# A perceiver block on one core: attention mixes issued in pairs, the context load and its transposes at other slots, and some of ScalarE's work on VectorE

## Chip, cores and metric

The kernel runs on one core of one Trainium2 chip. The metric is the device time of one execution in microseconds (us), as a median over runs; lower is better.

## What is computed

Two batches of 128 query rows (E = 512) go through a cross-attention over 2048 context rows per batch, a self-attention block and a linear layer on values quantised to a 6-bit grid, each behind a layer norm and added to its input. All is float32. Cut to what matters here:

```python
def xattn(input, encoded, Wq, bq, Wkv, bkv, Wo, bo):       # H = 16 heads of D = 32
    q = heads(input @ Wq + bq)                             # 128 rows a batch
    k, v = heads(encoded @ Wkv + bkv)                      # 2048 rows a batch
    scores = einsum('bhqd,bhkd->bhqk', q, k) / sqrt(D)
    attn = softmax(scores, axis=2)                         # over the QUERIES, not the keys
    out = einsum('bhqk,bhkd->bhqd', attn, v)
    return merge(out) @ Wo + bo

x = x + xattn(layernorm(x), ctx_1024, ...)
x = x + self_attn(layernorm(x), ...)                       # 4 local heads, 12 causal linear heads
x = x + quantised(layernorm(x)) @ quantised(W).T + bias
```

Since the softmax runs over the queries, each context row has its own maximum and sum, and the context can be taken in stretches without rescaling anything.

## The kernel before

The context is cut into 8 units of 512 rows (4 per batch). A unit has 16 slots; a slot is one 128-row tile `t` of one group `m` of four heads, and four slots with the same `m` are a quarter (`q` counts quarters, 32 in all, `g` counts slots, 128 in all). Slots are numbered below within their unit, 0 to 15; 16, 17 and 18 are the first three of the next unit.

Each engine runs its own list, written out by hand as a loop over `g`, and the engines meet at semaphores:

- TensorE in slot `g`: the three score matmuls (`scores`, L828); every second slot a piece (`keys`, L756 to L758, or `values`, L766 to L768), which projects the context to 128 key columns or 128 value rows in 12 matmuls, as high times high, high times low and low times high parts; and at the last slot of a quarter `mix` (L835), the attention-weighted sum of the quarter before, 16 matmuls with 32-column weights (32 records). `PLAN` puts pieces of a unit's own keys (K2, K3) at slots 0 and 4, keys of the next unit (K0, K1) at slots 8 and 12, and values of the next unit (V0 to V3) at slots 2, 6, 10 and 14 (V0 of the unit after next thus stands at slot 18, in the next unit).
- VectorE in slot `g`: it drains the value piece of the slot before (`drain_V`, L1192), takes the negative maximum of the scores (`negmax`, L1382), then drains a key piece's low part (`drain_K`, L1179), and after that, by table, context work, the reciprocal of the sums (L1390), steps that quantise the linear layer's weight (`QUANT_IN`) and steps of the self-attention of batch 0, which lie between the slots of units 4 to 6.
- ScalarE in slot `g`: four exponentials (`exps`, L689), the high part of a key piece (`split_K`, L573), and by table context work and copies for batch 0.
- GpSimd scales a quarter's values by the reciprocal sums (`scale`, L493).
- SyncE issues the DMAs in order: `move_keys` copies a key piece's high part in six and its low part in two transfers to where the scores read it (L381, L386); `reload_raw` loads a unit's context, 1 MB in four transfers (L365); the rest are weights, each once, and copies of queries.

Context work for unit `u`, done during unit `u - 2`: VectorE transposes four chunks of the loaded context (`turn`, L1165), ScalarE takes the high part of each (`split_turned`, L565), VectorE the low part (`turned_low`, L1170). Before the first piece of that unit, V0, TensorE waits for all four low parts. In the kernel before there is one buffer `raw`; the chunks are turned at slots 6, 8, 10 and 12, the low parts follow two slots behind, and the load for the unit after is issued behind the last transpose. All of that lies a unit ahead of its use.

At the end, for batch 1, TensorE runs `ffn(0)`, then `keep_clock` with ten matmuls whose results nobody reads (dummies, L774), then `quant_T(1)` (L872), four transposes of what VectorE's last quantising step wrote (L1141), and `ffn(1)` (L1012).

Of the kernel before, what the change touches and what calls it, by code (L numbers as in the profile page):

```python
# [37 lines left out]
PLANES = 3  # L38
K_COPIES_FIRST, K_COPIES = 6, 8
# [36 lines left out]
TURN = {slot_of(u, 0, 6 + 2 * c): (c, u + 2) for u in range(UNITS - 2) for c in range(C)}  # L76
LOW_BEHIND = 2
# [11 lines left out]
QUANT_IN = (0, 1, 2, 3, 4, 5, 7, 9, 15)  # L89
QUANT_SLOTS = [g for g in range(3, 74) if g % SLOTS in QUANT_IN or g > 61][:QUANT_STEPS * C]  # L90

WEIGHT_TURN = (78, 80, 82, 83)
# [47 lines left out]
def perceiver_block(nc, x, ctx_in, xWq, xbq, xWkv, xbkv, xWo, xbo, aWq, aWk, aWv, aWo, abo, fW, fb, out):  # L140
    cx = ExitStack()
    with cx:
# [9 lines left out]
        raw = sb("raw", [P, UT, E])  # L152
# [12 lines left out]
        ex = sb("ex", [P, 2, UT, HG, TQ])  # L165
# [6 lines left out]
        bias_rows = sb("bias_rows", [P, 3, E])  # L172
# [37 lines left out]
        wkv_raw = ex_f.rearrange("p (c n) -> p c n", c=C)  # L210
# [6 lines left out]
        wo_sb = (over_q[:], raw[:])  # L217
# [62 lines left out]
        rows_loaded, abo_loaded, fw_loaded = (sem(n) for n in ("rows_loaded", "abo_loaded", "fw_loaded"))  # L280
# [30 lines left out]
        blocks_raw = raw[:].rearrange("p t (q r) -> p (t q) r", r=P)  # L311
        natural_raw = raw[:].rearrange("p t (m k) -> p t k m", k=C)
        chunk_raw = raw[:].rearrange("p t (q a k) -> p k (t q) a", k=C, a=D)
# [35 lines left out]
        def k_stage(m, u):  # L349

            if u == 0:
                return (k_hi[:, 0], k_hi[:, 1], k_lo[:], q1_lo[:].rearrange("p c q -> p (c q)"))[m]
            return k_hi[:, K_NUM["K", m, u] % 2]
# [4 lines left out]
        def _(sp):  # L358
            def reload_raw(u):
                if u == 1:  # L360
                    sp.wait_ge(piece, NUM["T", C - 1, 0] + 1)
                else:
                    sp.wait_ge(turned, turned_at(C - 1, u - 1))
                for i in range(HG):
                    sp.dma_start(blocks_raw[head_rows(i)], ctx_blocks[u % UNITS_PER_B, u // UNITS_PER_B, i]  # L365
                                 ).then_inc(ctx_loaded, 16)
# [4 lines left out]
            def move_keys(m, u):  # L371

                if u:
                    sp.wait_ge(scored, slot_of(u - 1, m, UT - 1) + 1)
                sp.wait_ge(hi, HI["K", m, u] + 1)
                stage = k_stage(m, u)
                for plane, first, rows in ((0, 0, slice(0, D)), (0, D, slice(0, D)),
                                           (1, 0, slice(D, 3 * D)), (1, 2 * D, slice(D, 3 * D)),
                                           (2, 2 * D, slice(3 * D, P)), (2, 3 * D, slice(3 * D, P))):
                    size = rows.stop - rows.start  # L380
                    sp.dma_start(kS[first:first + size, m, plane].bitcast(F32), stage[rows].bitcast(F32)  # L381
                                 ).then_inc(k_moved[m], 16)
                if u:
                    sp.wait_ge(drained, NUM["K", m, u] + 1)
                    for plane, first, rows in ((0, 2 * D, slice(0, 2 * D)), (2, 0, slice(2 * D, P))):
                        sp.dma_start(kS[first:first + 2 * D, m, plane].bitcast(F32), k_lo[rows].bitcast(F32)  # L386
                                     ).then_inc(k_moved[m], 16)
# [8 lines left out]
            sp.dma_start(raw[:], context(0)).then_inc(first_loaded, 16)  # L396
# [9 lines left out]
            for n, row in enumerate((xbkv[E:2 * E], xbo, fb)):  # L406
                sp.dma_start(bias_rows[:, n], row.partition_broadcast(P)).then_inc(rows_loaded, 16)
# [5 lines left out]
            reload_raw(2)  # L413
# [3 lines left out]
            for g in range(ALL_SLOTS):  # L417
                if g in PLAN and PLAN[g][0] == "K":
                    move_keys(*PLAN[g][1:])
                if g in TURN:  # L420
                    c, u = TURN[g]
                    if c == C - 1 and u + 1 < UNITS:
                        reload_raw(u + 1)
                    if c == C - 1 and u + 1 == UNITS:
                        sp.wait_ge(turned, turned_at(c, u))
                        sp.dma_start(wo_sb[1], weight(xWo)).then_inc(w_loaded["o", 1], 16)
# [24 lines left out]
            sp.wait_ge(piece, LAST_OF_WKV)  # L451
            for n, w, place in zip("qkv", (aWq, aWk, aWv), (aWq_sb, aWk_sb, aWv_sb)):
                sp.dma_start(place[1], weight(w)).then_inc(w_loaded[n, 1], 16)
            sp.wait_ge(done["final"], 1)
# [8 lines left out]
        def _(pool):  # L463
# [59 lines left out]
            for q in range(QUARTERS - 1):  # L523
                scale(q)
                if q == 0:
                    pool.wait_ge(xn_ready, B)
                    pool.wait_ge(rows_loaded, 16 * 3)
                    for b in range(B):
                        add_bias(1, b)
# [17 lines left out]
        def _(act):  # L547
# [15 lines left out]
            def split_turned(c, u):  # L563
                act.wait_ge(turned, turned_at(c, u))
# [118 lines left out]
            def exps(g):  # L683
                q, t = divmod(g, UT)
                act.wait_ge(maxed, g + 1)
                if t == 0 and q >= 2:
                    act.wait_ge(mixed, B + q - 1)
                for j in range(HG):
                    ins = nc.scalar.activation(ex[:, q % 2, t, j], score[t][:, j * TQ:(j + 1) * TQ], ACT.Exp,  # L689
# [3 lines left out]
            for g in range(ALL_SLOTS):  # L693
                exps(g)
                if g in PLAN and PLAN[g][0] == "K":
                    split_K(*PLAN[g][1:])
                if g in TURN:
                    split_turned(*TURN[g])
# [17 lines left out]
                if g == LOC_OUT:  # L716
                    loc_out(0)
                if g == GLOB_OUT:
                    glob_out(0)
# [21 lines left out]
        def _(pe):  # L741
# [262 lines left out]
            def ffn(part, groups):  # L1004
                b, bank, cols = ffn_parts[part]
                pe.wait_ge(done["quant_T_out"], b + 1)
                if b == 0:
                    nc.tensor.matmul(bank[:, cols], ident[:], bias_rows[:, 2, cols], start=True, stop=False)
# [11 lines left out]
            for g in range(ALL_SLOTS):  # L1020
# [11 lines left out]
                if t == UT - 1 and q:  # L1032
                    mix(q - 1)
# [62 lines left out]
            keep_clock(10, att[1], xt_filler)  # L1096
# [5 lines left out]
        def _(dve):  # L1102
# [57 lines left out]
            def turn(c, u):  # L1160
                if c == 0:
                    dve.wait_ge(ctx_loaded, 16 * HG * u)
                    if u >= 2:
                        dve.wait_ge(piece, max(NUM["K", C - 1, u - 2], NUM["V", UT - 1, u - 2]) + 1)
                nc.vector.transpose(ctx_turned[:, u % 2, c].rearrange("p (j d) -> p j d", d=D), chunk_raw[:, c]  # L1165
# [6 lines left out]

            def drain_K(m, u):
                dve.wait_ge(hi, HI["K", m, u] + 1)
                n, bank = K_NUM["K", m, u], bank_of["K", m, u]
                if u:
                    _, m1, u1 = K_ORDER[n - 1 if n > C else 2]
                    dve.wait_ge(k_moved[m1], k_moved_at(u1))
                    ins = nc.vector.scalar_tensor_tensor(k_lo[:], bank[:], bk_col[:, m:m + 1],  # L1179
# [44 lines left out]
            dve.wait_ge(rows_loaded, 16 * 3)  # L1224
# [151 lines left out]
            for g in range(ALL_SLOTS):  # L1376
# [9 lines left out]
                if g - LOW_BEHIND in TURN:  # L1386
                    turned_low(*TURN[g - LOW_BEHIND])
# [3 lines left out]
                if g in TURN:  # L1391
                    turn(*TURN[g])
# [21 lines left out]
                if g == KV_OUT:  # L1414
                    kv_out(0)

# [29 lines left out]
            nc.vector.tensor_tensor(xt[:, 1], self_bank[1][:], bias_rows[:, 2], ALU.add).then_inc(done["rows_kept"], 1)  # L1446
# [24 lines left out]
```

## Time and profile before

| what | value |
|---|---|
| device time, median of 3 runs | 344.73 us (343.72 to 346.34) |
| profiled execution, its own time | 343.61 us |
| its span, first to last instruction | 341.9 us |
| TensorE matmul busy | 332.0 us, 97% |
| VectorE, ScalarE, GpSimd busy | 254.6, 249.1, 49.2 us |
| TensorE clock granted, mean | 1.000 of full speed (the upper of its two levels, 2.4 GHz) |

How to read it: 1.7 us of the profiled time lie around the span. Matmuls are pipelined, so a busy TensorE is not one at its peak; the chain of waits (the work that ended last, followed back) tells how long the next matmul took to come, and is what sums are made from. Times in rows are us from the span's start.

### The profile page before, as it was taken

To read this page: it belongs to the slowest core of one execution; us is meant where nothing else is said; L and a number is where in the kernel's file an instruction comes from. 1 tells how busy PE (TensorE), PEld (TensorE's weight loads), DVE (VectorE), ACT (ScalarE), POOL (GpSimd) and SP (SyncE) were. 2 spreads that over 40 slices of the span, in tenths; PEclk is the share of its full clock that TensorE was granted. 3 is DMA by queue.
4 is the path that set the end of the run, shared out by engine and by line. 5 is a ranking of instruction groups with operands and counts; after the bars stand their busy time and mean duration, and the time that the engine had idled before them with its cause. 6 is when DMAs were issued, how large, how long until landed. Compare 5 with 4: busy or idle time off the path is not lost.

```text
span 341.9 us, 7427 instructions
## 1 busy us (share of the span) xinstructions
PE 332.0 (97%) x2576; PEld 265.3 (78%) x2576; DVE 254.6 (74%) x453; ACT 249.1 (73%) x1163; POOL 49.2 (14%) x60
## 2 busy tenths in 40 slices
PE   6999999999999999999999999999999999899896
PEld 6888788888888888888886788688788888635555
DVE  2969859975987797787868997578655755648892
ACT  3456479985998699877995699787899898944300
POOL 8000032111112012100120121111111111200000
PEclk9999999999999999999999999999999999999999
DMA  7997931496359634994396459583643444840001
GB/s 257 291 281 201 199 66 35 113 200 141 93 125 209 152 88 119 204 235 116 80 222 201 127 168 198 134 280 79 196 114 94 99 102 115 272 157 1 2 0 61
DMA packets 43814, 49.78 MB, mean 146 GB/s; under 512 B 5112, under 2 KB 25344, under 8 KB 43648
## 3 DMA queue, kind: packets, MB, share of 16 engines
q1 hardware_dynamic: 43760, 49.30, 56.7%
q8 instruction: 20, 0.33, 0.4%
q14 instruction: 18, 0.15, 0.2%
q10 hardware_dynamic: 16, 0.00, 0.0%
HBM read 23.60 MB, written 0.52 MB: 71 GB/s over the span
## 4 chain that ended last, share of the span: by engine, by line
PE 89%; DVE 4%; ACT 3%; DMA 2%; issue 1%; POOL 0%; SPq 0%
PE score L828 14%; PE att L835 9%; PE proj L766 8%; PE proj L768 8%; PE proj L767 8%; PE proj L758 8%; PE proj L757 8%; PE proj L756 8%; ACT ex L689 2%; PE score L802 2%; DMA raw<-in_ctx 2%; PE att L774 1%; PE proj L991 1%; PE score L1012 1%; PE att L1012 1%
## 5 line engine op out<-in xcount | busy, mean ns | idle before, releaser
L689 ACT ACTIVATE ex<-score,negmax 128x128 f32<-128x128 f32 x512 | 181.1, 392 | 41.2 <-DVE negmax L1382 40.8
L689 ACT ACTIVATION_READ_ACCUMULATOR ex<-score,negmax 128x1 f32 x512 | 118.6, 232 | 0.0
L1382 DVE TENSOR_REDUCE negmax<-score 128x4 f32<-128x512 f32 x128 | 85.9, 679 | 27.1 <-PE score L828 26.9
L493 POOL TENSOR_TENSOR vn<-v,rsums 128x512 f32<-128x512 f32 x31 | 33.9, 1095 | 230.9 <-DVE rsums L1390 230.9
L766 PE MATMUL proj<-wkv_hi,ctxT_hi 128*128 128x512 f32 (+1 forms) x144 | 53.5, 371 | 0.0
L768 PE MATMUL proj<-wkv_hi,ctxT_lo 128*128 128x512 f32 (+1 forms) x144 | 53.2, 369 | 0.0
L767 PE MATMUL proj<-wkv_lo,ctxT_hi 128*128 128x512 f32 (+1 forms) x144 | 53.1, 369 | 0.0
L758 PE MATMUL proj<-ctxT_hi,wkv_lo 128*128 128x512 f32 x120 | 47.5, 396 | 0.0
L756 PE MATMUL proj<-ctxT_hi,wkv_hi 128*128 128x512 f32 x120 | 47.5, 396 | 0.0
L757 PE MATMUL proj<-ctxT_lo,wkv_hi 128*128 128x512 f32 x120 | 47.5, 396 | 0.0
L835 PE MATMUL att<-ex,vn 128*32 128x128 f32 x1024 | 34.8, 276 | 0.8 <-POOL vn L493 0.8
L828 PE MATMUL score<-q1S,kS 128*128 128x256 f32 x192 | 35.0, 302 | 0.3 <-ACT ex L689 0.3
L828 PEld LDWEIGHTS score<-q1S,kS 128*128 128x128 f32 x192 | 27.5, 188 | 8.6 <-issue 6.2
L828 PEld LDWEIGHTS score<-q0S,kS 128*128 128x128 f32 x192 | 28.1, 188 | 6.5 <-issue 2.6
L828 PE MATMUL score<-q0S,kS 128*128 128x256 f32 x192 | 31.8, 288 | 0.5 <-ACT ex L689 0.5
L1179 DVE SCALAR_TENSOR_TENSOR k_lo<-proj,bk_col,k_hi 128x512 fp32r<-128x512 f32 x28 | 20.9, 748 | 15.1 <-DMA kS<-k_lo 9.6
L835 PEld LDWEIGHTS att<-ex,vn 128*32 128x32 f32 x1024 | 25.9, 109 | 6.6 <-DVE vn L1423 1.5
L768 PEld LDWEIGHTS proj<-wkv_hi,ctxT_lo 128*128 128x128 f32 x144 | 27.0, 188 | 5.1
L766 PEld LDWEIGHTS proj<-wkv_hi,ctxT_hi 128*128 128x128 f32 x144 | 27.0, 188 | 4.2 <-DVE v L1192 0.4
L767 PEld LDWEIGHTS proj<-wkv_lo,ctxT_hi 128*128 128x128 f32 x144 | 27.0, 188 | 3.9
L1165 DVE STREAM_TRANSPOSE ctx_turned<-raw 128x512 f32<-128x512 f32 x28 | 29.6, 1065 | 0.0
L758 PEld LDWEIGHTS proj<-ctxT_hi,wkv_lo 128*128 128x128 f32 x120 | 22.6, 188 | 5.4
(251 smaller groups left out, 416.0 us busy)
## 6 DMA issues: line engine op xcount, KB each, us to landing
kS<-k_hi SPq DMA_DIRECT2D x120, 64.0 KB, 2.1
kS<-k_hi SPq DMA_DIRECT2D x60, 128.0 KB, 2.4
kS<-k_lo SPq DMA_DIRECT2D x58, 128.0 KB, 2.3
raw<-in_ctx SPq DMA_DIRECT2D x28, 256.0 KB, 5.1
raw<-in_ctx SPq DMA_DIRECT2D x1, 1024.0 KB, 5.3
v<-in_L_xattn_Wq SPq DMA_DIRECT2D x1, 1024.0 KB, 9.4
ex<-in_L_xattn_Wkv SPq DMA_DIRECT2D x1, 1024.0 KB, 10.0
fw<-in_L_ffn_weight SPq DMA_DIRECT2D x4, 256.0 KB, 7.1
```

Of the source, the lines that this page charges most:

```text
L493: nc.gpsimd.tensor_tensor(vn[:, q % 2].rearrange("p t (j d) -> p t j d", j=HG), v[:, u % 2, :, m * P:(m + 1) * P].rearrange("p t (j d) -> ...
L689: ins = nc.scalar.activation(ex[:, q % 2, t, j], score[t][:, j * TQ:(j + 1) * TQ], ACT.Exp, bias=negmax[:, t, j:j + 1], accum_out=sums[:, ...
L756: nc.tensor.matmul(bank[:], wkv_hi[:, c, w], ctxT_hi[:, par, c], start=c == 0, stop=False)
L757: nc.tensor.matmul(bank[:], wkv_hi[:, c, w], ctxT_lo[:, par, c], start=False, stop=False)
L758: ins = nc.tensor.matmul(bank[:], wkv_lo[:, c, w], ctxT_hi[:, par, c], start=False, stop=c == C - 1)
L766: nc.tensor.matmul(bank[:, cols], ctxT_hi[:, par, c, k], wkv_hi[:, c, w], start=c == 0, stop=False)
L767: nc.tensor.matmul(bank[:, cols], ctxT_hi[:, par, c, k], wkv_lo[:, c, w], start=False, stop=False)
L768: ins = nc.tensor.matmul(bank[:, cols], ctxT_lo[:, par, c, k], wkv_hi[:, c, w], start=False, stop=c == C - 1)
L828: ins = nc.tensor.matmul(score[t][:, plane * TQ:(plane + 2) * TQ], kS[:, m, plane, k], qS[b][:, m, plane], start=plane == 0, stop=True, sk ...
L835: ins = nc.tensor.matmul(att[b][D * j:D * j + D, m * TQ:(m + 1) * TQ], vn[:, q % 2, t, j * D:(j + 1) * D], ex[:, q % 2, t, j], start=False ...
L1165: nc.vector.transpose(ctx_turned[:, u % 2, c].rearrange("p (j d) -> p j d", d=D), chunk_raw[:, c]).then_inc(turned, 1)
L1382: nc.vector.tensor_reduce(negmax[:, t], score[t][:].rearrange("p (j q) -> p j q", j=HG), AX.X, ALU.max, negate=True).then_inc(maxed, 1)
```

## The change

1. Mixes in pairs: up to quarter 28 `mix(q - 2)` and `mix(q - 1)` both stand at the last slot of an even quarter, and odd quarters have none. `ex` gets a third buffer for it.
2. Context: `raw` gets two buffers and shares its memory with `ctxT_hi`, so the load for unit `u + 2` may start only when the last piece of unit `u` has read `ctxT_hi`, which is K3 at slot 4. SyncE issues it at slot 5, behind the copies of K3. The four transposes stand at slots 11 and 12 (two each), the high parts at 13 and 14, the low parts at 15 and 16, and ScalarE waits for the fourth transpose before the first high part. Quantising steps move to other slots.
3. `k_lo` gets two buffers. `bias_rows` loses its third row; the last bias is loaded near the end.
4. VectorE takes the high parts of the last unit's keys (`last_high`) and the copies of the first batch's head outputs from ScalarE.
5. Six dummies in place of ten.

```diff
+EX = 3
+PAIRED = 28
...
-TURN = {slot_of(u, 0, 6 + 2 * c): (c, u + 2) for u in range(UNITS - 2) for c in range(C)}
-LOW_BEHIND = 2
+RELOAD, TURN = 5, {11: (0, 1), 12: (2, 3)}
+HIGH, LOW = {13: (0, 1), 14: (2, 3)}, {15: (0, 1), 16: (2, 3)}
...
-QUANT_IN = (0, 1, 2, 3, 4, 5, 7, 9, 15)
+QUANT_IN = (2, 3, 4, 5, 6, 7, 8, 10, 14)
...
-        raw = sb("raw", [P, UT, E])
+        with ExitStack() as until_turned:
+            raw = until_turned.enter_context(nc.sbuf_tensor("raw", [P, 2, UT, E], F32))
         ctxT_hi = sb("ctxT_hi", [P, 2, C, UK], F32R)
...
-        k_lo = sb("k_lo", [P, UK], F32R)
+        k_lo = sb("k_lo", [P, 2, UK], F32R)
...
+            def last_use(u):
+                return max(NUM["K", C - 1, u], NUM["V", UT - 1, u]) + 1
             def reload_raw(u):
...
-                    sp.wait_ge(turned, turned_at(C - 1, u - 1))
+                    sp.wait_ge(piece, last_use(u - 2))
...
             for g in range(ALL_SLOTS):
+                if g % SLOTS == RELOAD:
+                    u = g // SLOTS
+                    if u + 2 < UNITS:
+                        reload_raw(u + 2)
...
             def split_turned(c, u):
-                act.wait_ge(turned, turned_at(c, u))
+                act.wait_ge(turned, turned_at(C - 1, u))
...
                 if t == UT - 1 and q:
-                    mix(q - 1)
+                    if q <= PAIRED and q % 2 == 0:
+                        mix(q - 2)
+                    if q > PAIRED or q % 2 == 0:
+                        mix(q - 1)
...
-            keep_clock(10, att[1], xt_filler)
+            keep_clock(6, att[1], xt_filler)
...
             def turn(c, u):
                 if c == 0:
                     dve.wait_ge(ctx_loaded, 16 * HG * u)
-                    if u >= 2:
-                        dve.wait_ge(piece, max(NUM["K", C - 1, u - 2], NUM["V", UT - 1, u - 2]) + 1)
...
+            def last_high(m):
+                n, u = K_NUM["K", m, UNITS - 1], UNITS - 1
+                _, m2, u2 = K_ORDER[n - 2]
+                dve.wait_ge(k_moved[m2], k_moved_at(u2))
+                dve.wait_ge(piece, NUM["K", m, u] + 1)
+                nc.vector.tensor_scalar(k_stage(m, u), bank_of["K", m, u][:], bk_col[:, m:m + 1], None, ALU.add
+                                        ).then_inc(hi, 1)
...
                 if kind == "K":
                     drain_K(index, u)
-                if g - LOW_BEHIND in TURN:
-                    turned_low(*TURN[g - LOW_BEHIND])
+                for c, u in chunks_at(LOW, g):
+                    turned_low(c, u)
...
+                if g == LOC_OUT:
+                    dve.wait_ge(done["loc_done"], 1)
+                    nc.vector.tensor_copy(attnT[0][:, 0], loc_bank[0][:, 0:P]).then_inc(done["loc_out"], 1)
```

VectorE's list before, around slots 24 to 28 of the second unit, where the last two chunks are turned (`ctx_turned` is the transposed chunk, `ctxT_lo` its low part, `xn` and `small` belong to the quantising steps):

```order
L1170 TENSOR_TENSOR ctxT_lo<-ctx_turned,ctxT_hi 128x512
L1165 STREAM_TRANSPOSE ctx_turned<-raw 128x512
L1192 TENSOR_TENSOR v<-proj,bias_rows 128x512
L1382 TENSOR_REDUCE negmax<-score 128x4 x2
L1170 TENSOR_TENSOR ctxT_lo<-ctx_turned,ctxT_hi 128x512
L1390 RECIPROCAL rsums<-sums 128x16
L1165 STREAM_TRANSPOSE ctx_turned<-raw 128x512
```

VectorE's list now, slots 11 to 16 of the same unit, from the value drain of slot 11 to the last low part:

```order
L1221 TENSOR_TENSOR v<-proj,bias_rows 128x512
L1411 TENSOR_REDUCE negmax<-score 128x4
L1181 STREAM_TRANSPOSE ctx_turned<-raw 128x512 x2
L1411 TENSOR_REDUCE negmax<-score 128x4
L1419 RECIPROCAL rsums<-sums 128x16
L1181 STREAM_TRANSPOSE ctx_turned<-raw 128x512 x2
L1411 TENSOR_REDUCE negmax<-score 128x4
L1208 SCALAR_TENSOR_TENSOR k_lo<-proj,bk_col,k_hi 128x512
L1411 TENSOR_REDUCE negmax<-score 128x4
L1154 TENSOR_SCALAR xn<-xn 128x512
...
L1411 TENSOR_REDUCE negmax<-score 128x4
L1186 TENSOR_TENSOR ctxT_lo<-ctx_turned,ctxT_hi 128x512 x2
```

The dots leave out the drain of V3 (L1221), the maximum of slot 15 and the first two low parts. Two transposes moved ahead of the maximum of slot 12 and two ahead of that of slot 13, and the last low part stands behind the maximum of slot 16.

SyncE's list now, around slots 4 to 8 of the third unit (`kS` is where the scores read the keys, `raw` the loaded context):

```order
L397 DMA kS<-k_hi 32x512 x2
L397 DMA kS<-k_hi 64x512 x2
L397 DMA kS<-k_hi 32x512 x2
L402 DMA kS<-k_lo 64x512 x2
L407 DMA q1S<-q_lo 32x4x128
L381 DMA raw<-in_ctx 32x16x128 x4
L407 DMA q1S<-q_lo 32x4x128
L397 DMA kS<-k_hi 32x512 x2
```

The load of the context moved from behind the copies of K1 (slot 12) to behind those of K3 (slot 4), eight slots earlier in the unit but for a unit that is one nearer.

## Rows read from the trace of the kernel before

**Rows 1.** The page, part 4: shares of the chain that ended last, by engine.

```profile
PE 89%; DVE 4%; ACT 3%; DMA 2%; issue 1%; POOL 0%; SPq 0%
```

**Rows 2.** Waits of TensorE: who waited for whom, total, times, longest (us).

```profile
PE score L828 <- ACT ex L689: 0.9, 2, 0.5
```

**Rows 3.** Chain around one mix (start us, us, what); a piece between the dots.

```profile
98.64 0.35 PE score L828 x3
99.00 1.01 PE att L835 x32
100.01 0.55 PE score L828 x3
...
103.37 0.70 PE score L828 x6
```

**Rows 4.** Timeline, slot 4 of the fourth unit: scores, then the high part of K3.

```profile
141.07 0.62 PE L828 MATMUL score<-q0S,kS 128*128 128x256 f32 x3
...
144.60 0.69 ACT L573 ACTIVATE k_hi<-proj,bk_col 128x512 fp32r<-128x512 f32 x1 [0.56 <-PE proj L758]
```

**Rows 5.** Timeline of SyncE's queue: one key piece's copies, then a context load.

```profile
97.62 3.74 SPq L381 DMA_DIRECT2D kS<-k_hi  x6
101.41 1.24 SPq L386 DMA_DIRECT2D kS<-k_lo  x2
102.69 2.65 SPq L365 DMA_DIRECT2D raw<-in_ctx  x4
```

**Rows 6.** Line L365: landing of the loads from 102.7, then those from 135.3.

```profile
DMA to landing us min/median/max: 3.4/4.9/6.0
...
L365 SPq DMA_DIRECT2D raw<-in_ctx x4: 622/636/1907, 135.3 to 138.6; - x4
DMA to landing us min/median/max: 4.2/5.4/5.8
```

**Rows 7.** Timeline of VectorE: four transposes in a row; then operations back to back.

```profile
26.83 4.08 DVE L1165 STREAM_TRANSPOSE ctx_turned<-raw 128x512 f32<-128x512 f32 x4
...
164.73 0.75 DVE L1179 SCALAR_TENSOR_TENSOR k_lo<-proj,bk_col,k_hi 128x512 fp32r<-128x512 f32 x1 [0.23 <-ACT k_hi L573]
165.40 0.68 DVE L1382 TENSOR_REDUCE negmax<-score 128x4 f32<-128x512 f32 x1
166.00 0.68 DVE L1170 TENSOR_TENSOR ctxT_lo<-ctx_turned,ctxT_hi 128x512 fp32r<-128x512 f32 x1
...
170.05 0.25 DVE L1390 RECIPROCAL rsums<-sums 128x16 f32<-128x16 f32 x1 [0.38 <-ACT ex L689]
```

**Rows 8.** The page, part 6: the weight load that comes at unit 4's reload.

```profile
over_planes<-in_L_attn_Wq SPq DMA_DIRECT2D x1, 1024.0 KB, 6.2
```

**Rows 9.** Timeline around slots 13 to 15 of unit 5: a high part, lv's copy, dots.

```profile
238.40 0.68 ACT L565 ACTIVATE ctxT_hi<-ctx_turned 128x512 fp32r<-128x512 f32 x1
...
241.50 0.28 ACT L647 ACTIVATE xn<-att 128x128 f32<-128x128 f32 x1
...
242.96 1.12 PE L925 MATMUL att<-lk_blocks,xn 128*128 128x512 f32 x2
```

**Rows 10.** Timeline of the end: quantising steps, transposes, ffn(0), dummies, ffn(1).

```profile
323.70 0.69 DVE L1141 SCALAR_TENSOR_TENSOR xn<-fw,small 128x512 f32<-128x512 f32 x1
...
324.68 0.63 PE L872 MATMUL att<-ident,xn 128*128 128x128 f32 x4
...
326.00 1.12 PE L1008 MATMUL att<-bias_rows,ident 128*128 128x512 f32 x2 [0.69 <-ACT outT L680]
...
330.39 4.48 PE L774 MATMUL att<-wdT,ident 128*128 128x256 f32 x20
...
332.70 0.69 DVE L1141 SCALAR_TENSOR_TENSOR xn<-ex,small 128x512 f32<-128x512 f32 x1
...
334.71 0.39 PE L872 MATMUL proj<-ident,xn 128*128 128x128 f32 x2
...
335.57 3.72 PE L1012 MATMUL score<-wdT,outT 128*128 128x256 f32 x16 [0.23 <-ACT outT L680]
```

More of the change, by code:

```diff
@@ L73, with chunks_at @@
 PLAN = plan_pieces()
-TURN = {slot_of(u, 0, 6 + 2 * c): (c, u + 2) for u in range(UNITS - 2) for c in range(C)}
-LOW_BEHIND = 2
+RELOAD, TURN = 5, {11: (0, 1), 12: (2, 3)}
+HIGH, LOW = {13: (0, 1), 14: (2, 3)}, {15: (0, 1), 16: (2, 3)}
+LAST_TURN = SLOTS * (UNITS - 2)
+def chunks_at(table, g):
+    return [(c, g2 // SLOTS + 2) for g2 in (g // SLOTS * SLOTS, g // SLOTS * SLOTS - SLOTS)
+            if 0 <= g2 < LAST_TURN for c in table.get(g - g2, ())]
 PROLOGUE = ([("T", c, 0) for c in range(C)] + [("K", m, 0) for m in range(C)]
@@ L88 @@
 QUANT_STEPS = 11
-QUANT_IN = (0, 1, 2, 3, 4, 5, 7, 9, 15)
-QUANT_SLOTS = [g for g in range(3, 74) if g % SLOTS in QUANT_IN or g > 61][:QUANT_STEPS * C]
-WEIGHT_TURN = (78, 80, 82, 83)
+QUANT_IN = (2, 3, 4, 5, 6, 7, 8, 10, 14)
+QUANT_SLOTS = [g for g in range(3, 74) if g % SLOTS in QUANT_IN or g > 64][:QUANT_STEPS * C]
+WEIGHT_TURN = (78, 81, 82, 83)
 QUANT_AT = {g: divmod(n, QUANT_STEPS) for n, g in enumerate(QUANT_SLOTS)}
@@ L310, in perceiver_block @@
         ctx_blocks = ctx_in.rearrange("b (n d j) (i r) -> n b i d j r", n=UNITS_PER_B, d=D, i=HG)
-        blocks_raw = raw[:].rearrange("p t (q r) -> p (t q) r", r=P)
-        natural_raw = raw[:].rearrange("p t (m k) -> p t k m", k=C)
-        chunk_raw = raw[:].rearrange("p t (q a k) -> p k (t q) a", k=C, a=D)
+        blocks_raw = [raw[:, par].rearrange("p t (q r) -> p (t q) r", r=P) for par in range(2)]
+        natural_raw = raw[:, 1].rearrange("p t (m k) -> p t k m", k=C)
+        chunk_raw = [raw[:, par].rearrange("p t (q a k) -> p k (t q) a", k=C, a=D) for par in range(2)]
         fW_blocks = fW.rearrange("(d j) (i r) -> i j d r", j=D, i=HG)
@@ L385, in move_keys @@
                     for plane, first, rows in ((0, 2 * D, slice(0, 2 * D)), (2, 0, slice(2 * D, P))):
-                        sp.dma_start(kS[first:first + 2 * D, m, plane].bitcast(F32), k_lo[rows].bitcast(F32)
+                        sp.dma_start(kS[first:first + 2 * D, m, plane].bitcast(F32), k_lo[rows, K_NUM["K", m, u] % 2].bitcast(F32)
                                      ).then_inc(k_moved[m], 16)
@@ L395, in _ @@
             load_wkv(0, slice(0, P))
-            sp.dma_start(raw[:], context(0)).then_inc(first_loaded, 16)
+            sp.dma_start(raw[:, 1], context(0)).then_inc(first_loaded, 16)
             load_wkv(1, slice(P, 2 * P))
@@ L405, in _ @@
             move_keys(1, 0)
-            for n, row in enumerate((xbkv[E:2 * E], xbo, fb)):
+            for n, row in enumerate((xbkv[E:2 * E], xbo)):
                 sp.dma_start(bias_rows[:, n], row.partition_broadcast(P)).then_inc(rows_loaded, 16)
@@ L417, in _ @@
             for g in range(ALL_SLOTS):
+                if g % SLOTS == RELOAD:
+                    u = g // SLOTS
+                    if u + 2 < UNITS:
+                        reload_raw(u + 2)
+                    elif u + 2 == UNITS:
+                        sp.wait_ge(piece, last_use(u))
+                        sp.dma_start(wo_sb[1], weight(xWo)).then_inc(w_loaded["o", 1], 16)
                 if g in PLAN and PLAN[g][0] == "K":
                     move_keys(*PLAN[g][1:])
[L420 to L426, printed above, removed]
                 if g in QUERIES_MOVE:
@@ L453, in _ @@
                 sp.dma_start(place[1], weight(w)).then_inc(w_loaded[n, 1], 16)
+            sp.wait_ge(drained, len(ORDER))
+            sp.dma_start(bias_rows[:, 0], fb.partition_broadcast(P)).then_inc(fb_loaded, 16)
             sp.wait_ge(done["final"], 1)
@@ L694, in _ @@
                 exps(g)
-                if g in PLAN and PLAN[g][0] == "K":
+                if g in PLAN and PLAN[g][0] == "K" and PLAN[g][2] < UNITS - 1:
                     split_K(*PLAN[g][1:])
-                if g in TURN:
-                    split_turned(*TURN[g])
+                for c, u in chunks_at(HIGH, g):
+                    split_turned(c, u)
                 if g == NORM_T_OUT:
@@ L1007, in ffn @@
                 if b == 0:
-                    nc.tensor.matmul(bank[:, cols], ident[:], bias_rows[:, 2, cols], start=True, stop=False)
+                    pe.wait_ge(fb_loaded, 16)
+                    nc.tensor.matmul(bank[:, cols], ident[:], bias_rows[:, 0, cols], start=True, stop=False)
                 for c in groups:
@@ L1162, in turn @@
                     dve.wait_ge(ctx_loaded, 16 * HG * u)
[L1163 to L1165 removed]
+                nc.vector.transpose(ctx_turned[:, u % 2, c].rearrange("p (j d) -> p j d", d=D), chunk_raw[u % 2][:, c]
                                     ).then_inc(turned, 1)
@@ L1390, in _ @@
                     nc.vector.reciprocal(rsums[:, (q - 1) % 2], sums[:, (q - 1) % 2]).then_inc(summed, 1)
-                if g in TURN:
-                    turn(*TURN[g])
+                for c, u in chunks_at(TURN, g):
+                    turn(c, u)
                 if g in WEIGHT_TURN:
@@ L1415, in _ @@
                     kv_out(0)
+                if g == LOC_OUT:
+                    dve.wait_ge(done["loc_done"], 1)
+                    nc.vector.tensor_copy(attnT[0][:, 0], loc_bank[0][:, 0:P]).then_inc(done["loc_out"], 1)
+                if g == GLOB_OUT:
+                    dve.wait_ge(done["glob_done"], 1)
+                    dve.wait_ge(done["attn_zero"], 2)
+                    nc.vector.tensor_copy(attnT[0][:, 1:, HALF:],
+                                          glob_bank[0][:, 0:GG * HALF].rearrange("p (m n) -> p m n", m=GG)
+                                          ).then_inc(done["glob_out"], 1)
             rows_1(C - 2)
@@ L1445, in _ @@
             late_half(done["quant_T_half"], done["quant_T_late"])
-            nc.vector.tensor_tensor(xt[:, 1], self_bank[1][:], bias_rows[:, 2], ALU.add).then_inc(done["rows_kept"], 1)
+            dve.wait_ge(fb_loaded, 16)
+            nc.vector.tensor_tensor(xt[:, 1], self_bank[1][:], bias_rows[:, 0], ALU.add).then_inc(done["rows_kept"], 1)
             for part in range(len(ffn_parts)):
```

40 lines of the change are left out of this document (19 added, 21 removed).

## Prediction

> **What bounds the kernel now.** I read the page first: TensorE is busy 97% of the span (the table above) and carries 89% of the chain [rows 1], so the time is TensorE's list plus what it waits. Then its waits: for the exponentials it waited 0.9 us in all, twice [rows 2]; through the eight units it meets no other wait of a size. Whatever VectorE, ScalarE and the DMAs do there is hidden as long as it is in time. So two questions decide: what goes from TensorE's list, and whether what was hidden is still in time.
>
> The chain around one mix [rows 3] gives TensorE's prices: scores 0.35 us a slot (0.70 for two), a mix 1.01, the scores right behind a mix 0.55, a piece 2.81 (from 100.56 to 103.37). A quarter is 1.01 + 0.55 + 0.35 + 0.70 + 2 x 2.81 = 8.23, a unit 32.9.
>
> **Pairs of mixes.** The scores behind a mix cost 0.20 us more than others [rows 3]; ahead of a mix the row shows 0.35, nothing extra. Mixes 0 to 27 become 14 pairs, so 14 of these seams go: 14 x 0.20 = 2.8 us less. Bounds: 0 if the second mix of a pair costs a start of its own, 14 x 0.25 = 3.5 if it also streams a little better. I take 2.8.
>
> **The context's new path.** This is the edit that decides. I follow one unit in the steady part (units 1 to 3) from t = 0, the start of slot 4, where TensorE begins with the scores and then K3.
>
> - K3's high part is ready at 144.60 + 0.69 - 141.07 = 4.2 [rows 4].
> - SyncE's eight copies of a key piece take 102.69 - 97.62 = 5.1 [rows 5]; the load is issued behind them, at 9.3. (In the kernel before it also stood behind eight copies, but a whole unit ahead of its use.)
> - From its first issue to its last landing the load takes 8.0: the fourth is issued 2.0 after the first [rows 5] and lands 6.0 later [rows 6]. The load at 135.3 took 138.6 + 5.8 - 135.3 = 9.1 [rows 6]. I take 8.0 and keep 7.5 (an estimate: half a microsecond off for a quieter moment) to 9.1. The context is there at 17.3.
> - VectorE comes to the first transpose at slot 11. TensorE reaches slot 11 after seven slots' scores and four pieces, 0.55 + 6 x 0.35 + 4 x 2.81 = 13.9; then VectorE has the drain and the maximum, so it would be there at about 15.2 and now waits some 2 us for the load. In its list everything later stands behind that wait.
> - From 17.3 VectorE has: four transposes 4.1 [rows 7]; the maxima of slots 12 to 16, the drain of V3 and four low parts, ten operations at 0.60 (from start to start, 165.40 to 166.00), 6.0; the key drain 0.67 (164.73 to 165.40); the reciprocal 0.2 (0.25 less the overlap); a quantising step of 0.4 to 0.6, taken as 0.5. Sum 11.5, and 0.1 until the last result is written: the fourth low part is done at 28.9.
> - A result of VectorE reaches TensorE's next matmul 0.3 later (323.70 + 0.69 to 324.68 [rows 10]), so V0 can begin at 29.2.
> - TensorE without that wait: slots 4 to 11 with their scores and pieces to the end of slot 11's scores, 0.55 + 7 x 0.35 + 4 x 2.81 = 14.2; a pair of mixes 2.0; slots 12 to 15 with K1 and V3, 0.55 + 3 x 0.35 + 2 x 2.81 = 7.2; scores of slots 16, 17 and 18 and K2, 1.05 + 2.81 = 3.9. That is 27.3.
>
> So TensorE would wait 29.2 - 27.3 = 1.9 us at V0, say 2.0, in each of units 1 to 3: 6.0 us. With 7.5 or 9.1 for the load it is 1.4 to 3.0 a unit. Nothing can hide it: TensorE's list behind V0 is the critical one, and the delay repeats, since the next unit's K3 starts later by as much. ScalarE's high parts at slots 13 and 14 stand behind the same wait and come close to being last; if they are, the wait grows.
>
> Even if the load came early a smaller wait would stay, by the order alone: from the end of V3 VectorE has the drain, two maxima and four low parts, 7 x 0.60 + 0.1 + 0.3 = 4.6 [rows 7, 10], while TensorE needs 0.70 + 2.81 + 0.70 = 4.2 to reach V0. That is 0.4 us. Unit 0's load is issued some ten slots' work ahead of its use, so there I count 0.4.
>
> Unit 4: SyncE issues the attention's query weights, 1 MB, right ahead of the reload; alone that load took 6.2 us [rows 8], so the context lands later by up to about 5. TensorE has more in this unit (two parts of a projection, transposes, a product) that gives most of it back; one of these, the transposes, itself waits for a norm that stands behind the late transposes on VectorE. Bounds 0 to 3; I take 1.7.
>
> Unit 5: at slot 15 the mix goes from ahead of `dots`, 1.01 earlier for it, and two high parts of 0.65 (start to next start about that [rows 9]) now stand ahead of lv's copy on ScalarE. Before, the copy ended at 241.78 and the dots began at 242.96. Now the copy ends about 1.3 later, and with 0.3 to TensorE that is 243.4, while the dots could begin at 242.0. A wait of 1.4; bounds 0 to 1.4, as VectorE's lighter slots may let ScalarE start earlier; I take 1.2.
>
> **Other parts.** Two buffers for low parts take away waits on VectorE that TensorE never saw [rows 2]: 0. The last unit's high parts and head copies move from ScalarE to VectorE; ScalarE is ahead by then, its last stretch of exponentials begins when TensorE's scores come, so 0 (bounds -0.5 to +0.5, as K3's copies start about 0.7 later). The bias loaded near the end is issued when the last value piece is drained, long ahead of its use: 0.
>
> Dummies: ten take 4.48 from 330.39 to 334.87, 0.43 each (two records each [rows 10]). Six end at 333.1. VectorE's last quantising step ends at 333.39, and by the same 0.3 the transposes begin at 333.7 instead of 334.7: 1.0 us less. Bounds 0 and 1.7 (four dummies).
>
> TensorE then stands still for some 0.6 us ahead of those transposes. It stood 0.69 us before the row at 326.00 [rows 10], and the clock granted was full over the whole span, so I charge nothing. The Trainium skill (TensorE: Matmul & The Clock Gate, "Why this matters for your kernels") warns that pauses between bursts of matmuls make the clock drop to the lower level; by that rule the product behind would take longer, which is rival C below.
>
> **Sum.** -2.8 + 0.4 + 6.0 + 1.7 + 1.2 - 1.0 = +5.5 us. On the profiled execution's own time, 343.61, that is 349.1; this execution lies 1.1 under the median of 344.73, on which it is **350.2 us**. The Trainium skill (DMA: Bandwidth & Descriptors, "Rules for kernel authors") says to issue a DMA early and wait for it late, so that its cost overlaps with compute; the change shortens that distance from more than a unit to about six slots, and by that rule too it loses.
>
> **Rivals.**
> A. The load is in time: it lands in 6 us or VectorE comes to slot 11 later than I think. For it: the first of four transfers lands after 3.4 us [rows 6]; against it: the transpose waits for all four. Then only the order's 0.4 remains in units 0 to 4, and the dots: -2.8 + 2.0 + 1.2 - 1.0 = -0.6, 344.1 us. It decides if the context is there by 15.8 (27.7 less 0.3, 0.1 and 11.5).
> B. No wait reaches TensorE at all, since VectorE and ScalarE pass these slots faster than the rows of the kernel before, as they have fewer things in the slots around. For it: TensorE hardly ever waited [rows 2]. Against it: the ten operations of 0.60 are back to back in the rows already. Then -2.8 - 1.0: 340.9 us. This is the side on which the change is faster; it decides from V0's low parts being written within 27.0 of slot 4.
> C. The forecast, and with six dummies the clock falls to its lower level ahead of the last product, 16 records from 335.57 on that take 3.7 us [rows 10]: at 1.2 instead of 2.4 GHz that is 3.7 more, 353.9 us. Against it the 0.69 us of standstill at 326.00 that left the clock full.
> D. The change's mixes save nothing, as a second mix has its own start: 2.8 more than the forecast, 353.0 us.
>
> **How the numbers follow.** Chances: forecast 0.64, A 0.16, B 0.13, C 0.03, D 0.04. The forecast's own range is 346.5 to 353.5: 1.4 to 3.0 a unit in three units makes -1.8 to +3.0, the bounds of unit 4, of the dots and of the dummies partly add. The range of 8 in 10 reaches down to A: 342.5 to 353.5. About 1% (3.4 us) is what a measurement of this kernel can tell from no change. Faster by over 1% (under 341.3) is most of B: 0.11. Within 1% (341.3 to 348.2) are A, the rest of B and the lower end of the forecast, 0.26. Slower by over 1%: 0.63.
>
> **What would show it.** In the profile after: two mixes of 2.0 us in a row and scores of 0.55 half as often (the pairs); VectorE idle before its first transpose of a unit by about 2 us, released by the load; TensorE idle before V0, released by VectorE's low part, some 2 us in units 1 to 3 and 0.4 in unit 0; a wait ahead of the dots on ScalarE's copy; the last transposes of the end behind VectorE's last quantising step with six dummies ended before. If the unit's period falls from 32.9 to 32.5, the step on the load is wrong; if the seams stay, that on the pairs; if TensorE waits at other places than V0 and the dots, I have missed a mechanism.

## The result, and the profile after

The changed kernel takes 352.25 us, the median of 4 runs (350.73 to 353.06), against 345.29 for the kernel before (343.72 to 346.34, 4 runs): a ratio of 1.0208, interval 1.0177 to 1.0238. It is slower by some 7 us; 350.2 was forecast. The profiled execution took 353.06 us, its span is 351.3.

The page of the changed kernel, parts 1, 2 and 4, where [rows 1] show 89% for TensorE:

```profile
PE 330.2 (94%) x2568; PEld 265.8 (76%) x2568; DVE 257.3 (73%) x459; ACT 246.5 (70%) x1157; POOL 50.2 (14%) x60
...
PEclk9999999999999999999899999999999999999999
...
PE 53%; DVE 19%; DMA 14%; ACT 5%; SPq 4%; issue 3%; POOL 0%; DVEq 0%; ACTq 0%
```

TensorE's busy time is down (332.0 before), its span up. The chain of what ended last now leaves TensorE for almost half its length and runs over VectorE and DMAs. The waits of TensorE, where [rows 2] had 0.9 us for the exponentials:

```profile
PE proj L780 <- DVE ctxT_lo L1186: 3.1, 3, 1.6
PE score L842 <- ACT ex L707: 2.5, 3, 1.7
...
PE proj L770 <- DVE k_lo L1208: 1.4, 2, 1.1
PE att L886 <- DVE xn L1134: 1.3, 1, 1.3
PE proj L780 <- DVE v L1221: 1.2, 1, 1.2
...
PE att L899 <- ACT outT L629: 1.1, 1, 1.1
PE att L939 <- ACT xn L665: 0.9, 1, 0.9
```

L780 is the value piece V0 behind the low parts; L939 are the dots. Three more are new or larger: the scores behind late exponentials (0.9 before), K2 (L770) behind a bank that VectorE has not drained, and the norm's transposes (L886, with L899 behind them). The timeline of unit 1, of SyncE, VectorE and TensorE in turn (compare [rows 5] and [rows 7]):

```profile
81.28 3.75 SPq L397 DMA_DIRECT2D kS<-k_hi  x6
85.08 1.23 SPq L402 DMA_DIRECT2D kS<-k_lo  x2
86.36 2.66 SPq L381 DMA_DIRECT2D raw<-in_ctx  x4
...
91.57 0.68 DVE L1411 TENSOR_REDUCE negmax<-score 128x4 f32<-128x512 f32 x1
94.31 2.10 DVE L1181 STREAM_TRANSPOSE ctx_turned<-raw 128x512 f32<-128x512 f32 x2 [2.05 <-DMA raw<-in_ctx]
...
104.17 1.29 DVE L1186 TENSOR_TENSOR ctxT_lo<-ctx_turned,ctxT_hi 128x512 fp32r<-128x512 f32 x2
...
105.61 0.47 PE L780 MATMUL proj<-wkv_hi,ctxT_hi 128*128 128x512 f32 x1 [1.32 <-DVE ctxT_lo L1186]
```

This is the forecast's chain link by link: eight copies, the load behind them, VectorE standing 2.05 us for it, the low parts late, TensorE standing 1.32 us at V0. The chain of waits through a pair of mixes one unit later, against [rows 3]:

```profile
143.36 0.35 PE score L842 x3
143.72 1.88 PE att L849 x64
145.60 0.55 PE score L842 x3
```

A pair takes 1.88 us where two single mixes take 2.02. Where the time went, stretch by stretch (each the difference of two starts of scores in TensorE's timeline, the last one to the start of the last product; us):

| from slot to slot | before | after | change | of it 14 pairs (below) | rest |
|---|---|---|---|---|---|
| 4 to 20, around unit 0's V0 | 32.91 | 32.71 | -0.20 | -0.70 | +0.5 |
| 20 to 36, unit 1 | 32.91 | 33.80 | +0.89 | -0.70 | +1.6 |
| 36 to 52, unit 2 | 32.91 | 34.72 | +1.81 | -0.70 | +2.5 |
| 52 to 68, unit 3 | 32.90 | 37.22 | +4.32 | -0.70 | +5.0 |
| 68 to 84, unit 4 | 38.53 | 40.71 | +2.18 | -0.70 | +2.9 |
| 84 to 116, with the dots | 68.74 | 68.19 | -0.55 | -1.40 | +0.85 |
| 116 to 127 | 15.75 | 15.93 | +0.18 | 0 | +0.2 |
| 127 to the last product | 38.58 | 37.43 | -1.15 | 0 | -1.15 |

The pair's price is read where nothing waits: from slot 40 to slot 48, two quarters, before 16.45 and after 16.10, so 0.35 a pair. The column of changes adds up to 7.5 us. The profiled execution lies 9.45 over the one of before; the other 2.0 are ahead of slot 0, whose scores began at 39.4 instead of 37.5 (V1's piece waits 1.2 for VectorE there, behind a late load of weights). One execution of another kernel below began at 39.5 too, the other nine between 37.3 and 37.9, with the same prologue: this belongs to the execution and not to the change.

### The profile page after: what moved, and what is told of

It reads as the page before. It is cut to its first block, busy times and chain, and to the rows that moved or that the text cites. A ratio compares the mean times of both kernels' runs of the same rounds, so it can differ in the third digit from the quotient of the medians.

```text
span 351.3 us, 7404 instructions
## 1 busy us (share of the span) xinstructions
PE 330.2 (94%) x2568; PEld 265.8 (76%) x2568; DVE 257.3 (73%) x459; ACT 246.5 (70%) x1157; POOL 50.2 (14%) x60
## 4 chain that ended last, share of the span: by engine, by line
PE 53%; DVE 19%; DMA 14%; ACT 5%; SPq 4%; issue 3%; POOL 0%; DVEq 0%; ACTq 0%
DMA raw<-in_ctx 10%; PE score L842 8%; PE att L849 6%; PE proj L780 5%; DVE ctx_turned L1181 5%; PE proj L772 5%; PE proj L770 5%; PE proj L771 5%; PE proj L782 5%; PE proj L781 5%; DMA ex<-in_L_xattn_Wkv 4%; ACT ex L707 4%; DVE negmax L1411 3%; SPq L381 3%; DVE ctxT_lo L1186 2%
## 5 line engine op out<-in xcount | busy, mean ns | idle before, releaser
L780 PE MATMUL proj<-wkv_hi,ctxT_hi 128*128 128x512 f32 (+1 forms) x144 | 53.8, 374 | 4.3 <-DVE ctxT_lo L1186 3.1
L770 PE MATMUL proj<-ctxT_hi,wkv_hi 128*128 128x512 f32 x120 | 48.1, 401 | 1.4 <-DVE k_lo L1208 1.4
L1181 DVE STREAM_TRANSPOSE ctx_turned<-raw 128x512 f32<-128x512 f32 x28 | 28.7, 1068 | 12.7 <-DMA raw<-in_ctx 12.7
L842 PE MATMUL score<-q1S,kS 128*128 128x256 f32 x192 | 33.8, 299 | 2.0 <-ACT ex L707 2.0
L780 PEld LDWEIGHTS proj<-wkv_hi,ctxT_hi 128*128 128x128 f32 x144 | 27.0, 188 | 9.3 <-issue 3.7
L849 PE MATMUL att<-ex,vn 128*32 128x128 f32 x1024 | 31.9, 274 | 0.8 <-POOL vn L511 0.8
L842 PE MATMUL score<-q0S,kS 128*128 128x256 f32 x192 | 30.1, 285 | 0.5 <-ACT ex L707 0.5
L849 PEld LDWEIGHTS att<-ex,vn 128*32 128x32 f32 x1024 | 26.8, 110 | 4.7 <-DVE vn L1461 1.5
L1221 DVE TENSOR_TENSOR v<-proj,bias_rows 128x512 f32<-128x512 f32 (+1 forms) x36 | 22.5, 626 | 6.9 <-PE proj L782 6.8
```

The source lines that it names most:

```text
L770: nc.tensor.matmul(bank[:], wkv_hi[:, c, w], ctxT_hi[:, par, c], start=c == 0, stop=False)
L780: nc.tensor.matmul(bank[:, cols], ctxT_hi[:, par, c, k], wkv_hi[:, c, w], start=c == 0, stop=False)
L842: ins = nc.tensor.matmul(score[t][:, plane * TQ:(plane + 2) * TQ], kS[:, m, plane, k], qS[b][:, m, plane], start=plane == 0, stop=True, sk ...
```

## The experiments

All edits are to the changed kernel; ratios are to the kernel before.

### The load ahead of K3's copies

```diff
-RELOAD, TURN = 5, {11: (0, 1), 12: (2, 3)}
+RELOAD, TURN = 4, {11: (0, 1), 12: (2, 3)}
```

> The context's load is issued at slot 4, ahead of K3's eight copies instead of behind them; nothing else changes. Theory (the load lands late for VectorE's transposes, and TensorE pays at V0): the load starts some 5 us earlier and is there before slot 11. In the changed kernel the waits of the trace were about 0.5 (unit 0), 1.6, 2.5, 5.0 and 2.9 us (units 1 to 4), 12.5 in all; 0.4 a unit stays by the order of the operations, 2.0 in all. So 10.5 us less: about 342 us, a little faster than the kernel before (345.3). Rival 1 (TensorE waits at V0 because VectorE has the transposes bunched, whenever the load lands): no change, 352. Rival 2 (K3's copies, now behind 1 MB, are late for slot 12): the wait moves to the scores of slot 12, 1 to 3 us a unit, 346 to 352.

Measured: 1.0004 (0.9981 to 1.0027), median 346.15 us. Units 1, 2 and 4 take 32.69, 32.68 and 38.37: what they lose at V0 fell to 0.5 (two pairs under the 32.91 of before would be 32.21), near the theory's 0.4, and VectorE's transposes no longer wait for the load anywhere; rival 1 is out. In unit 3 rival 2 came true, in the timeline of SyncE and TensorE:

```profile
143.46 0.45 SPq L455 DMA_DIRECT2D over_q<-in_L_xattn_Wo  x1
144.13 4.15 SPq L381 DMA_DIRECT2D raw<-in_ctx  x4
148.38 5.44 SPq L397 DMA_DIRECT2D kS<-k_hi  x6
...
159.95 0.59 PE L842 MATMUL score<-q0S,kS 128*128 128x256 f32 x3 [3.10 <-DMA kS<-k_lo]
```

There another 1 MB, the attention's output weights, stands ahead of the load, and behind both, K3's copies are late for slot 12. The unit takes 37.37, 4.7 over its neighbours: 3.1 are this wait, and some 1.6 a stretch at the lower clock behind it (last section). So the load's place is the cost in four units, and unit 3 has a second one.

### The output weights behind the load

```diff
-QUERIES_MOVE, OUT_WEIGHT_LOAD = range(9, 9 + 3 * Q_COPIES, 3), 50
+QUERIES_MOVE, OUT_WEIGHT_LOAD = range(9, 9 + 3 * Q_COPIES, 3), 54
```

> The changed kernel with the output weights' load (1 MB, and the row of biases with it) issued in slot 54 behind the context's load, instead of in slot 50 ahead of K3's copies. Theory (unit 3's 5 us of waits are 2.5 us of the load's place and 2.5 us from this load, which ran beside K3's copies and pushed the context's landing from 5.9 to 8.9 us behind the issue of its last part): unit 3 falls to about 2.5, 349.7 us. Rival (unit 3 waits for another reason, as the quantising steps or lateness handed on from unit 2): 352.

Measured: 1.0150 (1.0125 to 1.0174), 350.64 us, some 2.0 us less by the ratios. Unit 3 takes 36.20 in place of 37.22, not 34.7. The context did land earlier there, but now the weights stood ahead of K0's copies: by line L397 these six landed so, where the median over the changed kernel is 2.1 and 2.4:

```profile
L397 SPq DMA_DIRECT2D kS<-k_hi x6: 556/634/1636, 157.4 to 161.9; - x6
...
DMA to landing us min/median/max: 5.7/6.4/7.7
```

The collision moved one key piece on: K0's last low copy, issued at 163.2, landed 6.5 us later, and the scores of slot 64 began at 169.82, 2.2 us late. (The trace puts that wait down to exponentials, which had ended long before.) So of the 2.5 that theory gave this load 1.0 came; the place where the load was put had a price of its own, that wait and the lower clock behind it (last section).

### Both

```diff
-RELOAD, TURN = 5, {11: (0, 1), 12: (2, 3)}
+RELOAD, TURN = 4, {11: (0, 1), 12: (2, 3)}
...
-QUERIES_MOVE, OUT_WEIGHT_LOAD = range(9, 9 + 3 * Q_COPIES, 3), 50
+QUERIES_MOVE, OUT_WEIGHT_LOAD = range(9, 9 + 3 * Q_COPIES, 3), 54
```

> The load first (slot 4) and, besides, the output weights' load in slot 54, behind K3's copies of unit 3 instead of ahead of them. Theory (what the run with the load first still lost in unit 3, 3.1 us for K3's low copies at the scores of slot 60 and 1.5 us towards unit 4, is that K3's copies stood behind 2 MB on the queue; with 1 MB ahead of them they are in time): both go, and units 3 and 4 look like units 1 and 2: 4.7 us less than that run, about 341 us. Rival (K3's copies are late behind 1 MB in unit 3 too, or the output weights then collide with K0's copies): 344 to 346.

Measured: 0.9912 (0.9897 to 0.9926), 341.10 us, as the theory had it; units 0 to 3 are alike again (32.67 to 32.70 each). Line L381 of unit 1 and line L1186 over the program:

```profile
L381 SPq DMA_DIRECT2D raw<-in_ctx x4: 622/627/628, 78.5 to 80.5; - x4
...
DMA to landing us min/median/max: 3.5/4.6/5.6
```

```profile
who waited for it (us, times):
  PE proj L780: 1.1, 4
```

What is left at V0 is 1.1 us of idle TensorE in four units, where the trace of after had 3.1 at this row alone; by the stretches some 0.5 a unit is still lost there.

### Single mixes, with the late load and with the early one

```diff
-PAIRED = 28
+PAIRED = 0
```

In the changed kernel as it is:

> The changed kernel with the mixes one by one, the load where the change put it. Theory (TensorE's list and the load run beside each other from slot 4 to V0, and the later one counts): with three single mixes instead of one pair between them TensorE comes to V0 1.6 us later and waits that much less in units 1 to 4, so undoing the pairs costs 4.9 less 5 to 6: 351 to 352.5 us, no change. Rival (waits and list add up): 352.25 + 4.9 = 357.

Measured: 1.0171 (1.0145 to 1.0197), 351.19 us, as the theory had it in sum: undoing the pairs costs nothing while the load is late. Part of this tie is the clock: all four executions here ran at full clock, while three of the four of the changed kernel did not (mean granted 0.99 to 0.995), and the fourth took 350.73. Unit by unit the theory holds in unit 1 (32.94, no wait at V0 left) and not in unit 2 (35.37, where SyncE issued the load 0.9 later than with pairs). With the load first:

> As the run with the load first, with the mixes one by one again in place of pairs. Theory (a pair saves 0.35 us: 0.21 of a seam and 0.14 of a shorter second mix, 14 times): 4.9 us over that run, less up to 1 us of small waits that a longer list of TensorE hides: 3.9 to 4.9 more. Rival (a pair saves the seam alone, 0.20, as in the prediction): 2.8 more or less.

Measured: 1.0091 (1.0062 to 1.0119), 348.15 us, 0.0087 over its partner, 3.0 us, and 2.0 by the medians. This is the rival's number, but not for the rival's reason: units 1 and 2 take 32.90 and 32.91 against 32.69 and 32.68, so two pairs bring 0.2 a unit there, 0.70 less the 0.5 at V0 that single mixes hide. Over five units that hides 2.5, where I took off up to 1. (The two profiled executions differ too much in unit 3, 35.30 and 37.37, to be summed: here TensorE waited 2.37 for the copies and stayed at full clock, there it waited 3.10 and the clock fell behind.) With both loads in order:

> The kernel with the load first and the output weights behind, 341.1 us, with single mixes in place of the 14 pairs. Theory (a pair saves 0.35; where no load is late, what the pairs lose is only the 0.5 at V0 and the dots' wait, 2.5 and 0.8 us, which single mixes hide): 4.9 - 3.3 = 1.6 more, 342.7. Rival (a pair saves 0.20): 2.8 - 3.3, no difference or 0.5 less.

Measured: 0.9959 (0.9937 to 0.9982), 343.91 us. By the ratios this is 0.0047 or 1.6 us over the kernel with pairs (the two intervals together leave some 0.9 to either side), by the medians and by the stretches from slot 4 on 2.8. The run with one slot earlier in units 1 to 3, below, was measured beside this one and lies 4.2 under it by ratios and by stretches alike, 1.4 of them by its moved slots, which speaks for 2.8. Of these, 1.1 I had not counted: slots 100 to 116 take 31.15 here and 30.09 in the kernel before, also with single mixes, since the transposes of the dots wait 0.7 for ScalarE's copy L677 and a product behind them 0.4 for VectorE. What pairs bring in all is then 1.6 to 2.8 us out of 4.9; the rest they lose at V0 and at the dots.

### The dots

In ScalarE's loop the high parts go behind the attention's copies:

```diff
                 exps(g)
...
-                for c, u in chunks_at(HIGH, g):
-                    split_turned(c, u)
...
                 if g == DOTS_T_OUT:
                     dots_T_out(0)
+                for c, u in chunks_at(HIGH, g):
+                    split_turned(c, u)
```

> The changed kernel with the copies of lv and gv ahead of the high parts of slot 93 in ScalarE's list. Theory: TensorE's wait of 1.1 us ahead of the dots goes. Rival (the wait is for the exponentials, or the dots' weights' load): it stays.

Measured: the wait at the dots is gone and slots 92 to 100 take 18.89 in place of 19.82. But slots 92 to 104 take 26.03 against 26.01: the time comes back at the transposes of slot 101, which wait for another copy of ScalarE, in the waits of TensorE:

```profile
PE att L962 <- ACT fw L677: 0.8, 1, 0.8
```

So the wait at the dots costs nothing by itself; a second limit stands right behind it. (347.97 us is one run and says less than these stretches: its unit 3 alone took 1.4 less than the changed kernel's, for the reason in the last section.)

### Ten dummies

```diff
-            keep_clock(6, att[1], xt_filler)
+            keep_clock(10, att[1], xt_filler)
```

> The changed kernel with ten dummies again. Theory (in the changed kernel the last transposes wait for VectorE, in the kernel before for the dummies): the stretch from the scores of slot 127 to the end of the program is 1.0 to 1.2 us longer than in the changed kernel. Rival (that stretch is shorter for another reason, as VectorE's last steps coming earlier): no difference.

Measured (one run, 351.57 us): from slot 127 to the last product 38.58 us, as before the change, and 37.43 with six. The end of the changed kernel in the timeline, beside [rows 10]:

```profile
340.98 2.75 PE L788 MATMUL att<-wdT,ident 128*128 128x256 f32 x12
...
343.29 0.69 DVE L1159 SCALAR_TENSOR_TENSOR xn<-ex,small 128x512 f32<-128x512 f32 x1
...
344.03 0.51 PE L886 MATMUL proj<-ident,xn 128*128 128x128 f32 x2 [0.30 <-DVE xn L1159]
```

and with ten:

```profile
338.32 4.48 PE L788 MATMUL att<-wdT,ident 128*128 128x256 f32 x20
...
342.64 0.39 PE L886 MATMUL proj<-ident,xn 128*128 128x128 f32 x2
```

With six, the transposes wait for VectorE's last step; with ten, for the dummies, as VectorE's last step had ended at 341.31.

### A slot earlier

The kernel with both loads in order, with transposes, high and low parts one slot earlier in all units and the dots' edit (the lines are shown against that kernel):

```diff
-RELOAD, TURN = 4, {11: (0, 1), 12: (2, 3)}
-HIGH, LOW = {13: (0, 1), 14: (2, 3)}, {15: (0, 1), 16: (2, 3)}
+RELOAD, TURN = 4, {10: (0, 1), 11: (2, 3)}
+HIGH, LOW = {12: (0, 1), 13: (2, 3)}, {14: (0, 1), 15: (2, 3)}
```

> The run before, and the transposes, the high parts and the low parts each one slot earlier (transposes in slots 10 and 11), and in ScalarE's list the two copies lv and gv ahead of the high parts of their slot. Theory (0.5 us at V0 in each of five units is the order's own; the dots' 1.1 us is the two high parts ahead of lv's copy): 2.5 + 1.1 = 3.6 less, about 337.5 us. Rival (with the transposes one slot earlier VectorE meets the load again, and the wait at V0 stays or grows): 340 to 342.

Measured: 0.9966 (0.9952 to 0.9980), 342.89 us: slower than without. Units 1 and 2 take 32.20, 0.5 less, as the theory had it. But slots 68 to 84 lose 1.3 at the norm's transposes and slots 92 to 100 lose 2.5 at the dots. There the wait for lv's copy is now 1.80 instead of 0.94; the other 1.6 are the clock, which was 0.50 from 243.6 to 246.9, just behind that wait, with TensorE busy throughout. Eight of the 12 executions ran at full clock all the way and took 342.15 to 342.99, so the two waits alone make this kernel slower. Neither theory nor rival named these places. The same in units 1 to 3 alone, without the dots' edit:

```diff
-            if 0 <= g2 < LAST_TURN for c in table.get(g - g2, ())]
+            if 0 <= g2 < LAST_TURN for c in table.get(g - g2 + (1 <= g2 // SLOTS <= 3), ())]
```

> The kernel with the load first and the output weights behind, 341.1 us, with transposes, high and low parts one slot earlier in units 1 to 3 alone (not in unit 0, 4 and 5, where the run that moved them everywhere lost). Theory (0.5 us at V0 in each of these units is the order's own): 1.5 less, 339.6. Rival (a slot earlier costs as much in VectorE's other work, as the maxima or the quantising steps): 341.

Measured: 339.97 us, ratio 0.9837 (0.9799 to 0.9875), the fastest kernel here, faster than before by 1.6%. Units 1 to 3 take 32.19, 32.20 and 32.20, 0.7 under the kernel before: two pairs at 0.35 and no wait. By the stretches from slot 4 on it is 1.4 under the kernel without this edit, 1.5 expected.

## Why the forecast came out as it did

The sign was right, the time lies in the stated range, and the main step was shown. Two terms of the sum were mis-sized, in opposite directions: the pairs by 2.1 us, units 1 to 3 by 3.1. That the total came within some 2 us is therefore in part luck. Step by step:

- **The load's timing.** Forecast from slot 4 of a unit: issue at 9.3, context there at 17.3, VectorE waiting some 2, the low parts done at 28.9. Unit 1 measured, from the start of slot 4's scores at 77.0: 9.3, 17.3, 2.05 and 28.4. TensorE lost 1.6 there, 2.0 forecast. Moving the load alone took the wait for it away in units 1, 2 and 4. The Trainium skill (DMA: Bandwidth & Descriptors, "Rules for kernel authors") has a DMA issued early and waited for late; the load issued 5.9 earlier in the unit (3.4 instead of 9.3) agrees. The distances that the forecast compared there, more than a unit and about six slots, end at different places: from its issue to the first transpose the load had 13.4 us before (102.69 [rows 5] to 116.13) and has 8.0 now (86.36 to 94.31), to V0 34.1 and 19.2.
- **Units 2 and 3: the term of 2.0 a unit was mis-sized.** They lost 2.5 and 5.0. In unit 2 SyncE issues the load 0.7 later. In unit 3 I had overlooked a load in SyncE's list: the output weights, 1 MB, ahead of K3's copies, as I had counted the query weights in unit 4. The context's last part landed 8.9 after its issue and VectorE stood 5.5. And I let the wait reach TensorE at V0 alone, though I had written that VectorE's whole list stands behind it: there the maxima came late, so the exponentials and the scores (1.66), and the drain before K2 (1.14). Another 1.6 or so of unit 3's 5.0 is no wait: behind these two, TensorE ran at its lower clock for about 3 us (last section), which the forecast had not counted inside a unit. Three of the four measured executions have a mean granted clock of 0.99 to 0.995, so their median holds such a stretch too. In sum for units 1 to 3: 9.1 in place of 6.0.
- **Unit 4.** 2.9 in place of 1.7, inside its bounds of 0 to 3; the wait shows at the norm's transposes and what follows from them, as suspected, 1.3 and 1.1, and not at V0.
- **Unit 0.** 0.5, forecast 0.4: the order's own wait. One slot earlier it goes in units 1 to 3.
- **Pairs: the term of 2.8 was too small.** 14 x 0.35 = 4.9, above my upper bound of 3.5. The seam of 0.20 was right; I had no row for a mix behind a mix, and the second one is 0.14 shorter than the first.
- **The dots.** TensorE stood 0.93 us, and slots 92 to 100 are 0.86 longer, 1.2 with the pair in them counted at 0.35, as forecast. Behind them some 0.4 comes back (the kernel before waited 0.24 at the dots' transposes, and that wait is gone), so the net is 0.85.
- **Dummies.** 1.15 less, 1.0 forecast, by the mechanism named.
- **Costed at nothing.** The stretch with the last unit's keys is 0.2 longer, within the half microsecond allowed. The two low-part buffers and the bias show no wait of TensorE; they were not tried alone.

The sum is -4.9 + 0.5 + 9.1 + 2.9 + 0.85 + 0.2 - 1.15 = +7.5, forecast +5.5; the medians differ by 7.0. Rivals A and B fell, as the waits are there; D fell, as pairs save more than thought. Rival C's mechanism did come, but not at its place: the last product ran at full clock behind six dummies. TensorE stood 0.30 us ahead of the last transposes, against 1.66 and 1.14 in unit 3.

## What to carry to other kernels

When a transfer is moved nearer to its use, write down everything that its queue issues from there back to the last free moment, the rare weight loads too: one such load made one unit lose twice what its neighbour lost, the clock's part included. A saving on the bounding engine is worth its price only where the other chain (load, transpose, high and low part) is not late: here the pairs brought nothing while the load was late, and with the loads in order they are worth 1.6 to 2.8 us and the kernel is faster than before. And when a wait is removed, look at the next slots for the limit that stands behind it, as at the dots.

## What the runs showed of the hardware

The clock can halve in the middle of a unit. In unit 3 of the changed kernel TensorE stood still 1.66 us ahead of slot 64's scores and 1.14 ahead of K2 (timeline), and then (windows: PE busy, granted clock, DMA share, GB/s):

```profile
170.55 0.62 PE L842 MATMUL score<-q1S,kS 128*128 128x256 f32 x3 [1.66 <-ACT ex L707]
172.31 0.50 PE L770 MATMUL proj<-ctxT_hi,wkv_hi 128*128 128x512 f32 x1 [1.14 <-DVE k_lo L1208]
```

```profile
168.00:173.50 5.50, 2.70 (x14) 0.99 0.11 28
173.50:176.60 3.10, 3.10 (x9) 0.50 0.62 158
176.60:180.00 3.40, 3.40 (x18) 0.97 0.21 49
```

For about 3 us TensorE ran at 0.50, the lower of its two levels, 1.2 GHz, while it was working without a gap; K2 took from 172.31 to the next scores at 176.68, 4.4, where such pieces take 2.8, so this cost some 1.6 us. It began only when TensorE was busy again. The Trainium skill (TensorE: Matmul & The Clock Gate, "Why this matters for your kernels") warns of a lower clock behind pauses between bursts of matmuls; these rows agree, here behind waits shorter than those it warns of. The kernel with the load first shows the same 0.50 behind its 3.10 us wait, the one that only moves the output weights behind its 2.2 us, the one with ten dummies behind 1.40 and 1.13 us, and the one with everything a slot earlier behind 1.80 us. The one with single mixes and the load first stays at full clock behind 2.37 us; in the run with the dots' edit, unit 3's waits were 0.26 and 1.15, the clock stayed full, and the unit took 35.85 instead of 37.22. So a wait of TensorE of this size can cost some 1.6 us more than its own length, and what decides whether it does stays open with these few rows.
